# A graph-attention kernel: DMA transposes of the pair issued earlier, and masks made one tile further ahead

## The chip, the cores and the metric

The kernel runs on one NeuronCore of a Trainium2 chip. The metric is the device time of one execution in microseconds (us), lower is better. The median of three runs before the change is 249.43 us (249.34 to 249.51).

## The reference

Inputs are `x` (8 graphs of 1024 nodes with 128 features, float32), `adj` (8 x 1024 x 1024, int32; with these inputs an edge is 1 and no edge is 0) and four vectors `a_0` to `a_3` of 128. What the reference computes for one graph `h`, cut to what matters:

```python
e_k = leaky_relu(einsum('id,jd->ij', h * a_k, h), 0.2)
scores = where(adj == 1, e_0, -9e15)      # kinds 2, 3, 4 take e_1, e_2, e_3
alpha = softmax(scores, axis=-1)
out = layernorm(h + alpha @ h)            # over the 128 features, eps 1e-5
```

The kernel has a fast path for adjacencies of 0 and 1, and a general path that is taken only if a flag, worked out at the end, asks for it.

## The kernel before

The work is cut into 64 tiles `g` of 128 rows of one graph each; graph `b` holds tiles 8b to 8b+7 (T = 8). Every engine runs a program of its own, written out by hand as a loop over `g`, and the engines meet only in semaphores. Step `g` of each engine works on tiles a little ahead of `g`:

- SP (SyncE) issues the DMAs, in one queue: `load_adj` (L333, 512 KB for one tile, into one of six slots, once the mask six tiles before has been made), `load_x`, `load_squares` (x of the graph after the next in blocks of 32x32), `turn_x` (L474, the pair's two DMA transposes) and `store_out` (L364, the outputs of four tiles).
- POOL (GpSimd) turns an adjacency tile into a bf16 mask (`make_mask`, L492) and adds the mask of tile g+3 to `sloped` (`add_mask`, L504). Once in four tiles (a quad; Q = 4) it also works out 1/std and the shift of the layer norm for four tiles (L718, L727, L732, L735).
- PE (TensorE): `edges(g+3)` (L525, six matmuls of 512 columns into `ps_edge`, two slots), `transposes(g+1)` of the probabilities (L594; L621 for the last two tiles), `gather(g)` (L669, L671, L672, 24 matmuls with the transposed probabilities `pT_hi`, `pT_lo` and with `x_pair`). For tile 63 the mask is added by PE (L533) and not by POOL; so are the first three.
- ACT (ScalarE): `slope(g+3)` (L559), `split_high(g+1)` (L603), `exponentials(g+2)` (L581), and the final `normalise` of the tile seven before (L745).
- DVE (VectorE): `split_rest(g)` (L611), `residual(g-1)` (L685), statistics, and `merge(g+2)` (L571), which adds edges and sloped, takes the row minimum and frees the slot of `ps_edge` for the edges two tiles on.

The ring of one tile is edges, slope, add_mask, merge, and then the edges two tiles later.

Two operands of a graph are prepared during the graph before it. `hT` (slot b % 2) holds four parts of the transposed x in fp16: high, rest, and the same two scaled by a_0. ACT and DVE make them for both halves of the graph in the order high, rest (L417), scaled, scaled rest (L430); the rest of the second half is made in DVE's step 8b-5 and counted in `prep_rest_ready`, the last scaled rest in step 8b-4 and counted in `hT_ready`. `x_pair` (slot b % 2) is the same x the other way round, as gather wants it: two DMA transposes bring the parts high and rest of `hT` into it. The first gather of a graph, tile 8b, waits for both to land (`pair_landed`).

The code of the two helpers that the change concerns and of the loops that call them:

Of the kernel before, what the change touches and what calls it, by code (L numbers as in the profile page):

```python
# [28 lines left out]
WARM_UP = 7  # L29
WARM_GAP = 6  # L30
ADJ_SLOTS = 6
MASK_SLOTS = 6
X_SLOTS = 3
ROW_SLOTS = 3
Q = 4
# [9 lines left out]
def gnn_layer(nc, x, adj, a_all, out):  # L45
    B, N, D = x.shape
    T = N // P
# [4 lines left out]
    with ctx:  # L52
        def sb(name, shape, dt=F32):
            return ctx.enter_context(nc.sbuf_tensor(name, shape, dt))
# [4 lines left out]
        def sem(name):  # L59
            return ctx.enter_context(nc.semaphore(name))  # L60
# [50 lines left out]
        G = B * T  # L111
# [10 lines left out]
        adj_in = sb("adj_in", [P, ADJ_SLOTS, N], I32)  # L122
        mask = sb("mask", [P, MASK_SLOTS, N], BF16)
        ident_bf = sb("ident_bf", [P, P], BF16)
# [43 lines left out]
        prep_rest_ready = sem("prep_rest_ready")  # L168
        prep_scaled_ready = sem("prep_scaled_ready")
        hT_ready = sem("hT_ready")  # L170
# [157 lines left out]
        def load_adj(sp, g):  # L328
            if g >= ADJ_SLOTS:

                sp.wait_ge(mask_ready, g - ADJ_SLOTS + 1)
            s = g % ADJ_SLOTS
            sp.dma_start(adj_in[:, s, :], adjg[g]).then_inc(adj_loaded[s], 16)  # L333

        def load_first_half(eng, k):

            h = slice(k * Q, (k + 1) * Q)
            eng.dma_start(x_raw[:, 0, h, 0:D], xd[0, :, h, :]).then_inc(first_loaded[k], 16)

        def load_first_adj(eng, k):  # L340

            c = slice(k * BANK, (k + 1) * BANK)
            eng.dma_start(adj_in[:, 0, c], adjg[0][:, c]).then_inc(first_adj_loaded[k], 16)

        def load_x(sp, b):
            if b >= X_SLOTS:

                sp.wait_ge(y_ready, (b - X_SLOTS + 1) * T)
            s = b % X_SLOTS
            sp.dma_start(x_raw[:, s, :, 0:D], xd[b]).then_inc(x_loaded[s], 16)  # L350

        def load_squares(sp, b):

            if b >= 4:

                sp.wait_ge(turned_ready, 2 * (b - 3))
            for a in range(D // SQUARE):
                rows = slice(a * SQUARE, (a + 1) * SQUARE)
                sp.dma_start(x_squares[rows, b % 2, :].rearrange("r (m c) -> r m c", c=SQUARE),
                             x[b, :, rows].rearrange("(m r) c -> r m c", r=SQUARE)).then_inc(squares_loaded[b % 2], 16)  # L360

        def store_out(sp, i):
            sp.wait_ge(out_ready, i + 1)
            sp.dma_start(outq[i], y_out[:, i % 2, :, :]).then_inc(out_stored[i % 2], 16)  # L364
# [84 lines left out]
        def scale_first_x(pool):  # L449

            wait_x(pool, 0)
            pool.tensor_scalar(xs[:, :, :], x_raw[:, 0, :, 0:D], X_SCALE, 1.0, ALU.mult, ALU.mult).then_inc(xs_ready, 1)
# [13 lines left out]

        def turn_x(sp, b):

            sp.wait_ge(hT_ready, 2 * b + 2)
            if b >= 2:  # L470

                sp.wait_ge(pv_ready, (b - 1) * T)
            for part in range(2):
                sp.dma_start_transpose(x_pair[:, b % 2, :, (1 - part) * D:(2 - part) * D],  # L474
                                       hT[:, b % 2, part, :]).then_inc(pair_landed[b % 2], 16)

        def make_first_mask(pool, k):

            c = slice(k * BANK, (k + 1) * BANK)
            pool.wait_ge(first_adj_loaded[k], 16)  # L480
            return pool.tensor_scalar(mask[:, 0, c], adj_in[:, 0, c], -1.0, NO_EDGE, ALU.add, ALU.mult)

        def make_mask(pool, g):

            pool.wait_ge(adj_loaded[g % ADJ_SLOTS], 16 * (g // ADJ_SLOTS + (1 if g % ADJ_SLOTS else 0)))
            if g in range(MASK_SLOTS, MASK_SLOTS + PLAIN):

                pool.wait_ge(edges_ready, g - MASK_SLOTS + 1)
            if g >= MASK_SLOTS + PLAIN:

                pool.wait_ge(masked_ready, g - MASK_SLOTS - PLAIN + 1)
            pool.tensor_scalar(mask[:, g % MASK_SLOTS, :], adj_in[:, g % ADJ_SLOTS, :], -1.0, NO_EDGE,  # L492
                               ALU.add, ALU.mult).then_inc(mask_ready, 1)
# [263 lines left out]
        def needs_general(eng):  # L757

            eng.wait_ge(flag_ready, 1)
            return eng.value_load(fault_flag[0:1, 0:1]) != 0  # L760

        @block.sync
        def _(sp):
            sp.dma_start(a_0[:, :], a_all[0]).then_inc(a_0_loaded, 16)
            load_first_half(sp, 1)
            load_first_adj(sp, 1)
            for g in range(1, 4):
                load_adj(sp, g)
            load_x(sp, 1)
            for g in range(4, ADJ_SLOTS):  # L770
                load_adj(sp, g)
            load_x(sp, 2)
            for k in range(KINDS):
                sp.dma_start(a_cols[:, k:k + 1], a_all[k]).then_inc(a_loaded, 16)
            for g in range(ADJ_SLOTS, G):
                load_adj(sp, g)
                if g % T == 0 and g // T - 1 in range(1, B - 1):
                    turn_x(sp, g // T - 1)
                if g % T == 1 and g // T + 1 in range(2, B):
                    load_squares(sp, g // T + 1)  # L780
                if g % T == 4 and g // T + 1 in range(X_SLOTS, B):
                    load_x(sp, g // T + 1)
                if g % Q == 3 and g >= 5 * Q:
                    store_out(sp, g // Q - 5)
            turn_x(sp, B - 1)
            for i in range(QUADS - 5, QUADS - 1):
                store_out(sp, i)
            sp.wait_ge(out_ready, QUADS)
            sp.dma_start(outq[QUADS - 1][:, 0:2, :], y_out[:, 1, 0:2, :]).then_inc(last_stored[0], 16)
            sp.wait_ge(last_out_ready, 2)  # L790
            sp.dma_start(outq[QUADS - 1][:, 3, :], y_out[:, 1, 3, :]).then_inc(last_stored[2], 16)
            sp.wait_ge(out_stored[0], 16 * QUADS // 2)
            sp.wait_ge(out_stored[1], 16 * (QUADS // 2 - 1))
            general_needed = needs_general(sp)
            for k in range(3):
                sp.wait_ge(last_stored[k], 16)
            with sp.If(general_needed):
                general_sync(sp)

        @block.gpsimd  # L800
        def _(pool):
            pool.memset(ident[:, :], 0.0).then_inc(ident_zeroed, 1)
            pool.memset(power[:, :], -0.5)
            pool.memset(ones[:, :], 1.0)
            pool.wait_ge(ident_zeroed, 1)
            pool.affine_select(out=ident[:, :], in_=ident[:, :], compare_op=ALU.not_equal, fill=1.0, base=0,
                               pattern=[[-1, P]], channel_multiplier=1).then_inc(ident_ready, 1)
            pool.wait_ge(ident_ready, 1)
            pool.tensor_copy(ident_bf[:, :], ident[:, :]).then_inc(consts_ready, 1)
            pool.memset(x_pair[:, :, :, 2 * D:2 * D + 2], X_SCALE)  # L810
            pool.memset(x_raw[:, :, :, D:D + 1], 0.0)
            pool.memset(faults[:, 3 * G + 1:3 * G + 2], float(G)).then_inc(ones_ready, 1)
            scale_first_x(pool)
            make_first_mask(pool, 0)
            make_first_mask(pool, 1).then_inc(mask_ready, 1)
            make_mask(pool, 1)
            make_mask(pool, 2)
            for k in range(2):
                rest_first_x(pool, k)
            make_mask(pool, 3)  # L820
            make_mask(pool, 4)
            for g in range(G):
                if g % Q == 2 and g >= Q:
                    variances(pool, g - Q - 2, Q, variance_ready)
                    inverse_std(pool, g // Q - 1, g - Q - 2, Q)
                if g % Q == 3 and g >= Q:
                    shifts(pool, g // Q - 1, g - Q - 3, Q)
                if g + 3 < G - 1:
                    add_mask(pool, g + 3)
                if g + 5 < G:  # L830
                    make_mask(pool, g + 5)
            inverse_std(pool, QUADS - 1, G - Q, 2)
            shifts(pool, QUADS - 1, G - Q, 2)
            inverse_std(pool, QUADS, G - 2, 1)
            inverse_std(pool, QUADS + 1, G - 1, 1)
# [179 lines left out]
```

## Time and profile before

| | |
|---|---|
| median of three runs | 249.43 us (249.34 to 249.51) |
| profiled execution, its own time | 249.2 us |
| its span, first to last instruction | 247.4 us |
| mean granted TensorE clock | 0.995 |
| busy share PE, weight loads, DVE, ACT, POOL | 97%, 75%, 91%, 94%, 90% |
| mean DMA rate | 199 GB/s |

The span is one execution; the 1.8 us between span and time lie before the first and after the last instruction. A busy PE counts matmuls that overlap, with ends that are modelled, so its share does not say that it runs at its peak. What bounds a stage is read from what each engine waits for in it.

### The profile page before, as it was taken

What the parts mean: (1) busy time and instruction counts of PE and PEld (TensorE: products, weight loads), DVE (VectorE), ACT (ScalarE), POOL (GpSimd) and SP (SyncE); (2) the same over time, 40 slices, a digit from 0 to 9 for tenths busy, and PEclk for the clock granted to TensorE, in tenths of its full rate; (3) what the DMA queues carried; (4) which work ended last, traced back from release to release, by engine and by line L of the source; (5) the groups of instructions that cost most, each with busy time, mean ns of one, the idle gap of its engine ahead of it and who ended that gap; (6) DMA issues with size and microseconds to landing.
All of it is one profiled execution on the core that took longest, in us unless ns stands there. A gap on an engine that the chain in (4) does not pass through costs nothing.

```text
span 247.4 us, 6843 instructions
## 1 busy us (share of the span) xinstructions
PE 239.8 (97%) x2478; PEld 185.4 (75%) x2478; DVE 224.9 (91%) x540; ACT 231.6 (94%) x291; POOL 221.5 (90%) x205
## 2 busy tenths in 40 slices
PE   8999999999999999999999999999999999999982
PEld 3467877787788778778877877887788778778872
DVE  0669999999999999999998999999999998898896
ACT  2899989999999999999999999999999999999893
POOL 2949789999999999999999999999999999999723
PEclk9999999999999999999999999999999999999997
DMA  6999945997498956998499975899669554920104
GB/s 183 367 355 267 289 159 181 206 222 247 126 258 172 331 170 197 253 182 279 168 231 226 238 244 188 203 180 317 196 165 249 157 172 152 185 66 4 42 3 127
DMA packets 66673, 49.21 MB, mean 199 GB/s; under 512 B 41936, under 2 KB 58320, under 8 KB 66640
## 3 DMA queue, kind: packets, MB, share of 16 engines
q1 hardware_dynamic: 65824, 48.18, 72.8%
q10 hardware_dynamic: 816, 0.59, 0.8%
q8 instruction: 20, 0.33, 0.5%
q14 instruction: 13, 0.11, 0.1%
HBM read 40.90 MB, written 4.19 MB: 182 GB/s over the span
## 4 chain that ended last, share of the span: by engine, by line
issue 46%; POOL 46%; DMA 3%; DVE 2%; PE 1%; POOLq 1%; SPq 1%; ACT 0%
POOL mask L492 24%; POOL sloped L504 16%; DMA adj_in<-in_adj 3%; POOL std_inv L727 2%; POOL neg_mean L732 1%; POOL variance L718 1%; POOL x_pair L464 1%; POOL shift L735 1%; DVE pT_lo L636 0%; DVE pT_lo L611 0%; DVE neg_scores L571 0%; POOLq L52 0%; PE ps_out L669 0%; ACT pT_hi L630 0%; POOLq L503 0%
## 5 line engine op out<-in xcount | busy, mean ns | idle before, releaser
L504 POOL TENSOR_TENSOR sloped<-sloped,mask 128x1024 f32<-128x1024 f32 x60 | 128.2, 2137 | 7.3 <-ACT sloped L559 6.5
L525 PE MATMUL ps_edge<-hT 128*128 128x512 f16 x378 | 91.8, 379 | 0.2
L669 PE MATMUL ps_out<-x_pair,pT_hi 128*128 128x129 f16 x504 | 88.5, 220 | 0.5 <-DVE y L685 0.2
L672 PE MATMUL ps_out<-x_pair,pT_lo 128*128 128x129 f16 x504 | 88.5, 220 | 0.0
L671 PE MATMUL ps_out<-x_pair,pT_hi 128*128 128x128 f16 x504 | 88.4, 219 | 0.0
L611 DVE SCALAR_TENSOR_TENSOR pT_lo<-ps_trans,pT_hi 128x512 f16<-128x512 f32 x124 | 79.4, 681 | 7.7 <-ACT pT_hi L603 6.4
L571 DVE CUSTOM_DVE_ANT_0 neg_scores<-ps_edge,sloped 128x1024 f32<-128x1024 f32 x64 | 77.6, 1213 | 5.7 <-POOL sloped L504 3.6
L581 ACT ACTIVATE probs<-neg_scores,row_min 128x1024 f32<-128x1024 f32 x64 | 73.8, 1154 | 0.1
L559 ACT ACTIVATE sloped<-ps_edge 128x1024 f32<-128x1024 f32 x64 | 65.7, 1026 | 6.4 <-PE ps_edge L525 4.0
L594 PEld LDWEIGHTS ps_trans<-ident,probs 128*128 128x128 f32 x496 | 56.6, 141 | 15.6 <-ACT probs L581 8.1
L492 POOL TENSOR_SCALAR mask<-adj_in 128x1024 bf16<-128x1024 int32 x63 | 65.8, 1044 | 0.6 <-DMA adj_in<-in_adj 0.5
L594 PE MATMUL ps_trans<-ident,probs 128*128 128x128 f32 x496 | 65.1, 274 | 0.2
L603 ACT ACTIVATE pT_hi<-ps_trans 128x1024 f16<-128x1024 f32 x62 | 63.5, 1023 | 0.0
L525 PEld LDWEIGHTS ps_edge<-hT 128*128 128x128 f16 x378 | 34.3, 98 | 31.1 <-issue 1.0
L669 PEld LDWEIGHTS ps_out<-x_pair,pT_hi 128*128 128x128 f16 x504 | 49.3, 98 | 1.8 <-DMA x_pair<-hT 1.0
L671 PEld LDWEIGHTS ps_out<-x_pair,pT_hi 128*128 128x128 f16 x504 | 49.3, 98 | 0.6
L672 PEld LDWEIGHTS ps_out<-x_pair,pT_lo 128*128 128x128 f16 x504 | 49.3, 98 | 0.0
L745 ACT ACTIVATE y_out<-y,shift,std_inv 128x128 f32<-128x128 f32 x62 | 29.9, 491 | 0.8 <-DMA out<-y_out 0.8
L685 DVE SCALAR_TENSOR_TENSOR y<-x_raw,ps_out 128x129 f32<-128x129 f32 x63 | 21.7, 345 | 0.0
L727 POOL TENSOR_TENSOR std_inv<-variance,power 128x4 f32<-128x4 f32 (+2 forms) x18 | 17.2, 953 | 4.2 <-DVE variance L718 3.0
L691 DVE BATCH_NORM_STATS2 stats<-y 128x6 f32<-128x128 f32 x64 | 18.6, 290 | 0.1
L696 DVE BATCH_NORM_AGGREGATE mean_var<-stats 128x2 f32<-128x6 f32 x64 | 11.0, 172 | 0.0
(75 smaller groups left out, 119.0 us busy)
## 6 DMA issues: line engine op xcount, KB each, us to landing
adj_in<-in_adj SPq DMA_DIRECT2D x63, 512.0 KB, 4.3
out<-y_out SPq DMA_DIRECT2D x15, 256.0 KB, 4.4
x_raw<-in_x SPq DMA_DIRECT2D x7, 512.0 KB, 7.2
x_squares<-in_x SPq DMA_DIRECT2D x24, 128.0 KB, 5.0
x_raw<-in_x ACTq DMA_DIRECT2D x1, 256.0 KB, 3.7
x_raw<-in_x SPq DMA_DIRECT2D x1, 256.0 KB, 4.8
adj_in<-in_adj ACTq DMA_DIRECT2D x1, 256.0 KB, 4.6
adj_in<-in_adj SPq DMA_DIRECT2D x1, 256.0 KB, 5.6
```

Of the source, the lines that this page charges most:

```text
L492: pool.tensor_scalar(mask[:, g % MASK_SLOTS, :], adj_in[:, g % ADJ_SLOTS, :], -1.0, NO_EDGE, ALU.add, ALU.mult).then_inc(mask_ready, 1)
L504: pool.tensor_tensor(sloped[:, g % 2, c:N], sloped[:, g % 2, c:N], mask[:, g % MASK_SLOTS, c:N], ALU.add).then_inc(masked_ready, 1)
L525: last = pe.matmul(z[:, c:c + BANK], hT[:, b % 2, kind, rows], hT[:, b % 2, m, c:c + BANK], start=start, stop=stop)
L559: act.activation(sloped[:, g % 2, :], ps_edge[:, g % 2, :], ACT.Relu, scale=(1.0 - SLOPE) / SLOPE).then_inc(sloped_ready, 1)
L571: dve.tensor_tensor_reduce(out=neg_scores[:, g % ROW_SLOTS, :], in0=ps_edge[:, g % 2, :], in1=sloped[:, g % 2, :], scale=-1.0 / E_SCALE, s ...
L581: act.activation(probs[:, g % ROW_SLOTS, :], neg_scores[:, g % ROW_SLOTS, :], ACT.Exp, bias=row_min[:, g:g + 1], scale=-1.0).then_inc(prob ...
L594: last = pe.transpose(ps_trans[:, j, :], probs[:, g % ROW_SLOTS, j * P:(j + 1) * P], ident[:, :])
L603: act.activation(pT_hi[:, g % 2, :], ps_trans[:, :, :].rearrange("p t d -> p (t d)"), ACT.Copy, scale=P_SCALE).then_inc(hi_ready, 1)
L611: dve.scalar_tensor_tensor(pT_lo[:, g % 2, half], ps_trans[:, k * Q:(k + 1) * Q, :].rearrange("p t d -> p (t d)"), P_SCALE, pT_hi[:, g % 2 ...
L669: pe.matmul(place[:, 0:D + 1], pT_hi[:, g % 2, pj], x_pair[:, b % 2, j, D:2 * D + 1], start=(j == 0), stop=False)
L671: pe.matmul(place[:, 0:D], pT_hi[:, g % 2, pj], x_pair[:, b % 2, j, 0:D], start=False, stop=False)
L672: last = pe.matmul(place[:, 0:D + 1], pT_lo[:, g % 2, pj], x_pair[:, b % 2, j, D:2 * D + 1], start=False, stop=(j == T - 1))
```

## The change

Three things change. `turn_x` waits for `prep_rest_ready` (both high and both rest parts made, which are all that the transposes read) and no longer for `hT_ready` (all four parts). Its place in SP's queue for graphs 1 to 6 is behind the load of tile 8b+7 and no longer behind that of tile 8b+8. And POOL makes one more mask ahead of its loop, so that each step makes the mask of tile g+6 and not of tile g+5, with seven slots for masks in place of six.

```diff
-MASK_SLOTS = 6
+MASK_SLOTS = 7
...
         def turn_x(sp, b):
 
-            sp.wait_ge(hT_ready, 2 * b + 2)
+            sp.wait_ge(prep_rest_ready, 2 * b)
...
                 load_adj(sp, g)
-                if g % T == 0 and g // T - 1 in range(1, B - 1):
-                    turn_x(sp, g // T - 1)
+                if g % T == T - 1 and g // T in range(1, B - 1):
+                    turn_x(sp, g // T)
...
             make_mask(pool, 4)
+            make_mask(pool, 5)
             for g in range(G):
...
-                if g + 5 < G:
-                    make_mask(pool, g + 5)
+                if g + 6 < G:
+                    make_mask(pool, g + 6)
```

On SP, around the transposes of graph 2, stood before (the first row is the loads of tiles 21 to 23, the row behind the store that of tile 24, the one behind the transposes that of tile 25):

```order
L333 DMA adj_in<-in_adj 128x1024 [waits mask_ready] x3
L364 DMA out<-y_out 128x4x128 [waits out_ready]
L333 DMA adj_in<-in_adj 128x1024 [waits mask_ready]
L474 DMA_TRANSPOSE x_pair<-hT 128x8x128 [waits pv_ready,hT_ready]
L474 DMA_TRANSPOSE x_pair<-hT 128x8x128
L333 DMA adj_in<-in_adj 128x1024 [waits mask_ready]
L359 DMA x_squares<-in_x 32x32x32 [waits turned_ready]
```

and after the change, at the same place:

```order
L333 DMA adj_in<-in_adj 128x1024 [waits mask_ready] x3
L474 DMA_TRANSPOSE x_pair<-hT 128x8x128 [waits pv_ready,prep_rest_ready]
L474 DMA_TRANSPOSE x_pair<-hT 128x8x128
L364 DMA out<-y_out 128x4x128 [waits out_ready]
L333 DMA adj_in<-in_adj 128x1024 [waits mask_ready] x2
L359 DMA x_squares<-in_x 32x32x32 [waits turned_ready]
```

The transposes moved past one load and one store. The loads themselves wait for `mask_ready`, and since the masks are made one POOL step sooner, each of them may be issued one step sooner too.

On POOL, at the start of its loop, stood before (the third row is the mask of tile 3; the first add is that of tile 3, and the mask right behind it that of tile 5):

```order
L492 TENSOR_SCALAR mask<-adj_in 128x1024 [waits adj_loaded3]
L492 TENSOR_SCALAR mask<-adj_in 128x1024 [waits adj_loaded4]
L504 TENSOR_TENSOR sloped<-sloped,mask 128x1024 [waits mask_ready,sloped_ready]
L492 TENSOR_SCALAR mask<-adj_in 128x1024 [waits adj_loaded5]
L504 TENSOR_TENSOR sloped<-sloped,mask 128x1024 [waits mask_ready,sloped_ready]
```

and after the change:

```order
L492 TENSOR_SCALAR mask<-adj_in 128x1024 [waits adj_loaded3]
L492 TENSOR_SCALAR mask<-adj_in 128x1024 [waits adj_loaded4]
L492 TENSOR_SCALAR mask<-adj_in 128x1024 [waits adj_loaded5]
L504 TENSOR_TENSOR sloped<-sloped,mask 128x1024 [waits mask_ready,sloped_ready]
L492 TENSOR_SCALAR mask<-adj_in 128x1024 [waits adj_loaded0]
```

The mask of tile 5 moved ahead of the first add, and every later mask up by one place; at the other end of the loop, between the adds of tiles 61 and 62, no mask is left. The number of instructions on every engine is the same, and so are the sizes of all transfers.

## Rows read from the trace of the kernel before

**Rows 1.** The page, busy time of each engine and share of the span.

```profile
PE 239.8 (97%) x2478; PEld 185.4 (75%) x2478; DVE 224.9 (91%) x540; ACT 231.6 (94%) x291; POOL 221.5 (90%) x205
```

**Rows 2.** The page, the chain that ended last, by engine.

```profile
issue 46%; POOL 46%; DMA 3%; DVE 2%; PE 1%; POOLq 1%; SPq 1%; ACT 0%
```

**Rows 3.** POOL's timeline: start us, us, engine, line, operation; adds that open quads.

```profile
41.25 2.13 POOL L504 TENSOR_TENSOR sloped<-sloped,mask 128x1024 f32<-128x1024 f32 x1
...
69.98 2.14 POOL L504 TENSOR_TENSOR sloped<-sloped,mask 128x1024 f32<-128x1024 f32 x1
...
84.20 2.14 POOL L504 TENSOR_TENSOR sloped<-sloped,mask 128x1024 f32<-128x1024 f32 x1
...
98.63 2.13 POOL L504 TENSOR_TENSOR sloped<-sloped,mask 128x1024 f32<-128x1024 f32 x1
...
113.03 2.13 POOL L504 TENSOR_TENSOR sloped<-sloped,mask 128x1024 f32<-128x1024 f32 x1
...
227.86 2.13 POOL L504 TENSOR_TENSOR sloped<-sloped,mask 128x1024 f32<-128x1024 f32 x1
```

**Rows 4.** The waits over the whole span, one row: total, times, longest.

```profile
PEld ps_out L669 <- DMA x_pair<-hT: 1.0, 3, 0.4
```

**Rows 5.** Timeline of the weight loads, first gathers of graphs 1, 3, 5.

```profile
47.27 0.10 PEld L669 LDWEIGHTS ps_out<-x_pair,pT_hi 128*128 128x128 f16 x1 [0.36 <-DMA x_pair<-hT]
...
104.67 0.10 PEld L669 LDWEIGHTS ps_out<-x_pair,pT_hi 128*128 128x128 f16 x1 [0.37 <-DMA x_pair<-hT]
...
162.23 0.10 PEld L669 LDWEIGHTS ps_out<-x_pair,pT_hi 128*128 128x128 f16 x1 [0.29 <-DMA x_pair<-hT]
```

**Rows 6.** POOL's timeline, two adds with idle time before them (tiles 24, 34).

```profile
94.25 2.13 POOL L504 TENSOR_TENSOR sloped<-sloped,mask 128x1024 f32<-128x1024 f32 x1 [0.18 <-ACT sloped L559]
...
131.23 2.14 POOL L504 TENSOR_TENSOR sloped<-sloped,mask 128x1024 f32<-128x1024 f32 x1 [0.19 <-issue]
```

**Rows 7.** SP's timeline, the transposes of graph 3.

```profile
97.85 3.24 SPq L474 DMA_TRANSPOSE x_pair<-hT  x2
```

**Rows 8.** Timelines of DVE (graph 3's last rest) and POOL (mask in step 19).

```profile
84.09 0.69 DVE L417 SCALAR_TENSOR_TENSOR hT<-ps_prep,hT 128x512 f16<-128x512 f32 x1
```

```profile
89.91 1.05 POOL L492 TENSOR_SCALAR mask<-adj_in 128x1024 bf16<-128x1024 int32 x1
```

**Rows 9.** Issue to landing over the span: L474 transposes first, L333 loads second.

```profile
DMA to landing us min/median/max: 3.3/4.7/5.9
```

```profile
DMA to landing us min/median/max: 3.1/4.3/10.1
```

**Rows 10.** POOL's timeline at the start: masks 3 and 4, first add.

```profile
13.12 2.20 POOL L492 TENSOR_SCALAR mask<-adj_in 128x1024 bf16<-128x1024 int32 x2
18.54 2.14 POOL L504 TENSOR_TENSOR sloped<-sloped,mask 128x1024 f32<-128x1024 f32 x1 [3.23 <-ACT sloped L559]
```

**Rows 11.** DMA issues between 7.1 and 13.7 us: tile 5 (issued 7.10), tile 6 (13.23).

```profile
adj_in<-in_adj SPq DMA_DIRECT2D x1, 512.0 KB, 8.4
```

```profile
adj_in<-in_adj SPq DMA_DIRECT2D x1, 512.0 KB, 5.6
```

**Rows 12.** Timelines of the end: POOL's last add, ACT's, DVE's, PE's.

```profile
231.46 2.14 POOL L504 TENSOR_TENSOR sloped<-sloped,mask 128x1024 f32<-128x1024 f32 x1
```

```profile
229.34 1.03 ACT L559 ACTIVATE sloped<-ps_edge 128x1024 f32<-128x1024 f32 x1 [0.17 <-PE ps_edge L525]
...
233.33 1.03 ACT L559 ACTIVATE sloped<-ps_edge 128x1024 f32<-128x1024 f32 x1 [0.50 <-PE ps_edge L533]
```

```profile
233.64 1.23 DVE L571 CUSTOM_DVE_ANT_0 neg_scores<-ps_edge,sloped 128x1024 f32<-128x1024 f32 x1 [0.38 <-POOL sloped L504]
```

```profile
227.85 1.46 PE L525 MATMUL ps_edge<-hT 128*128 128x512 f16 x6
...
231.41 1.45 PE L525 MATMUL ps_edge<-hT 128*128 128x512 f16 x6
...
236.36 1.09 PE L621 MATMUL ps_edge<-ident,probs 128*128 128x128 f32 x8 [0.84 <-ACT probs L581]
237.62 0.22 PE L669 MATMUL ps_out<-x_pair,pT_hi 128*128 128x129 f16 x1 [0.17 <-DVE y L685]
```

## The prediction

> **What bounds the kernel now.** I read the page's busy shares first, then the chain that ended last, then POOL's timeline, then the waits. The shares alone don't decide: four engines stand at 90% or more [rows 1]. The chain does: 46% of it is POOL, 46% is "issue" (POOL's own instructions following each other without a wait), and everything else is 8% [rows 2]. In the timeline the reader sees what that means. From the add of tile 9 at 41.25 us to that of tile 61 at 227.86 lie 13 quads, 186.61 us, 14.35 us each [rows 3]. One quad without a gap, 69.98 to 84.20, takes 14.22 us; I take this as POOL's own work for four tiles (four adds, four masks, the small operations of the layer norm), since nothing stood idle in it. So of the 186.6 us, 13 x 14.22 = 184.9 are work of POOL and only 1.75 us are gaps. That is all that can be had in this stretch without taking work off POOL, and neither edit takes any off: masks and adds are as many as before.
>
> PE is the runner-up, very near: at the end its edges follow each other at 231.41 - 227.85 = 3.56 us [rows 12], or 14.24 for four tiles. So PE has next to nothing to give either, and a PE stall shows up at POOL only in part.
>
> **What the earlier transposes are worth.** PE waits for the pair three times, 1.0 us in all [rows 4]: 0.36, 0.37 and 0.29 us at the first gathers of graphs 1, 3 and 5 [rows 5]. Graphs 2, 4, 6 and 7 don't wait. The quad of POOL around the stall of graph 3 runs from 98.63 to 113.03, 14.40 us and 0.18 longer than the clean quad [rows 3]. A stall of 0.37 on PE thus costs 0.18 at POOL, and 0.19 lies in slack. Taking 0.19 off each stall, I expect 0.17 + 0.18 + 0.10 = **0.45 us** on the path, if the transposes land in time.
>
> Do they? For graph 3 they were issued at 97.85 [rows 7]. After the change they stand behind the load of tile 31, which waits for the mask of tile 25; that mask now takes the slot of POOL's step 19, 89.91 + 1.05 = 90.96 [rows 8]. The load's issue takes a third of a microsecond, so the transposes go out at about 91.4, 6.4 us sooner. Their new wait is met: the rest of the second half was done at 84.09 + 0.69 = 84.78 [rows 8]. So is the other one, that the graph before last has been gathered (nine PE steps before 104.67). The second transpose is issued about 1.6 us behind the first (half of 3.24, [rows 7]) and lands at most 5.9 us later [rows 9]: 91.4 + 1.6 + 5.9 = 98.9, and PE asks at 104.67 - 0.37 = 104.3. The margin is 5 us; the relaxed wait by itself gives nothing, as both semaphores were long there, and the place in the queue together with the earlier masks gives all of it.
>
> What is queued behind them on SP: one store and the load of tile 32, held up by the 3.24 us of issue. The load would go out near 95.5, and its mask is made seven POOL steps behind that of tile 25, near 89.9 + 7 x 3.59 = 115.0. Even with the slowest landing, 10.1 us [rows 9], that leaves 9 us. The store empties one of two output buffers, which ACT fills again a quad later. Both cost nothing.
>
> **What the mask ahead is worth at the start.** Masks 3 and 4 end at 13.12 + 2.20 = 15.32, and the first add waits for ACT until 18.54, idle for 3.23 us [rows 10]. Tile 5 was issued at 7.10 and lands 8.4 us later, at 15.5 [rows 11]; its mask runs from 15.5 to 16.6, all inside the idle time: cost nothing, with 1.9 us to spare. The mask of tile 6 is then due behind the first add, at 18.54 + 2.14 = 20.68, and its load landed at 13.23 + 5.6 = 18.8 [rows 11]: 1.9 us to spare. If that cover were gone, each microsecond of lateness would first eat POOL's small waits for ACT up to 40 us, so I take zero here; the bounds are 0 and, were tile 6 to land as late as the slowest load (10.1 us, at 23.3), 2.6 us less the waits that absorb it, at most +1.5.
>
> **And at the end.** Every step in between still has one add and one mask, so POOL's pace is unchanged. Between the adds of tiles 61 and 62 a mask of about 1.01 us falls away: the add of tile 62 could start at 231.46 - 1.01 = 230.45, and ACT has its operand ready at 229.34 + 1.03 = 230.37 [rows 12]. But what follows isn't POOL's any more. DVE stood idle for only 0.38 us before the merge of that tile, at 233.64, so 0.38 of the 1.01 can be passed on. Behind DVE stands PE: its transposes of tile 62 wait for ACT's exponentials until 236.36, which ACT couldn't start sooner, as it had just run the slope of tile 63 (233.33) and the split behind it. Only the next gather, at 237.62 with 0.17 us idle for DVE, can move up. I take **0.17 us**; bounds 0 and 0.38.
>
> The Trainium skill (Perfetto Trace Analysis, "Identifying the Most-Contended Engine") says that matmul occupancy is a poor measure of TensorE's headroom and that the share of weight loads is better. By that, 75% would leave PE a quarter of its time, nothing at the end would be PE's, and the gain there would be the 0.38; the distance of 3.56 us from edges to edges with no idle row between them says otherwise, and the sum goes by the rows.
>
> **The sum.** 0.45 + 0 + 0.17 = 0.62 us off the profiled execution, span 247.4 to 246.8, its time 249.2 to 248.6. The median of the runs is 0.23 above the profiled execution, and the same step gives 249.43 - 0.62 = 248.8 us, 0.25% faster. A measurement of this kernel can tell about 0.2% (0.5 us) from no change, so this stands just beyond it.
>
> **The rivals.**
> *The stall goes and its gap stays.* POOL also shows gaps where no DMA is waited for: 0.18 us before tile 24, for ACT [rows 6]. If the pace from one quad's opening add round the ring (merge, edges, slope) to the fourth add sets such gaps, they could remain in the quads of graphs 1, 3 and 5 too. For it: such gaps stand in most quads in which hT is prepared. Against it: the quad 69.98 to 84.20 holds the first gather of graph 2, has the same work, no stall and no gap. Then only the end gains: 249.43 - 0.17 = 249.3.
>
> *More goes than the stalls.* One quad has a gap of 0.19 us put down to issue, at 131.23, in the stretch in which graph 4's transposes are in flight [rows 6]. If their traffic is its cause, it may vanish with them (0.2), and the end may give its 0.38: 0.45 + 0.38 + 0.2 = 1.03, or 248.4.
>
> *Slower: the transposes hurt where they now lie.* They move from the quad in which graph 8b begins into the one before, where ACT and DVE prepare hT and POOL already has gaps. If each of the six moved pairs brought a stall of 0.19 us to POOL like that at 131.23, in quads with no slack, that is 6 x 0.19 = 1.14, and net +0.5: 249.95. It decides from about the fourth stall on. Against it: of seven pairs before, one shows such a gap.
> The Trainium skill (DMA: Bandwidth & Descriptors, "Queues, rings and completion order") says that each DMA engine takes up the descriptors of a ring in order, so that a load issued right behind a transpose stands behind it. By this rule the loads of tiles 32 and on land later than now; the 9 us of spare worked out above cover it, and the time would stay the forecast's.
>
> **How the numbers follow.** Forecast 0.50; gap stays 0.27; more goes 0.10; slower 0.13, into which I count a late tile 6 at the start. The likeliest gives 248.8. The range reaches down to just beyond "more goes" (248.4, by another 0.2 as the gaps left in the 1.75 us could shrink when PE comes earlier) and up past "gap stays" (249.3) to where half the stalls of the slower case would bring it, 249.7: 248.2 to 249.7. Of the forecast's 0.50 I put 0.40 beyond 0.5 us and 0.10 short of it. Faster: 0.40 + 0.10 = 0.50. Same: 0.10 + 0.27 = 0.37. Slower: 0.13.
>
> **What the profile after would show.** The transposes of graph 3 near 91.4 us; no wait of PE for x_pair; quads of 14.22 us in place of those at 41.25, 98.63 and 156; the mask of tile 5 done by 16.6 and the first add still at 18.5; the add of tile 62 right behind the shift, and the merge of tile 62 without an idle time of 0.38. I am wrong if quads 9, 25 and 41 keep their length without the stall, if new idle times of POOL stand in the quads in which the transposes now fly, or if POOL waits for a load at 20.7.

## The result, and the profile after

The changed kernel takes 249.19 us (median of 21 runs, 248.86 to 249.59), against 249.81 (median of 21 runs beside it, 249.11 to 251.81) before. The ratio is 0.9967, 95% interval 0.9954 to 0.998, so it is faster by about 0.3% (the medians alone give 0.25%), a little beyond what this measurement can tell from no change. The two profiled executions differ by less: span 247.1 against 247.4 us.

The page after: busy time of each engine, then the chain that ended last.

```profile
PE 239.5 (97%) x2476; PEld 185.2 (75%) x2478; DVE 224.6 (91%) x540; ACT 231.8 (94%) x291; POOL 221.4 (90%) x205
...
PE 42%; POOL 28%; issue 20%; ACT 4%; DVE 2%; DMA 2%; POOLq 1%; another core or an unknown queue 0%; SPq 0%; ACTq 0%
```

The shares are those of [rows 1], but the chain is not that of [rows 2]: it now runs over PE for 42% of the span. That 0.3 us of span change it so much suggests that two chains of nearly the same length lie side by side, over POOL and over PE; the page shows only the one that ended last.

SP's timeline after, the transposes of graph 3, and from the same run POOL's adds of tiles 9, 12, 13, 16, 17, 25, 28, 29 and 61 (start us, us, engine, line, operation, idle time before it and who ended it):

```profile
91.29 3.54 SPq L474 DMA_TRANSPOSE x_pair<-hT  x2
```

```profile
41.20 2.13 POOL L504 TENSOR_TENSOR sloped<-sloped,mask 128x1024 f32<-128x1024 f32 x1
...
51.03 2.15 POOL L504 TENSOR_TENSOR sloped<-sloped,mask 128x1024 f32<-128x1024 f32 x1
55.43 2.14 POOL L504 TENSOR_TENSOR sloped<-sloped,mask 128x1024 f32<-128x1024 f32 x1
...
65.47 2.14 POOL L504 TENSOR_TENSOR sloped<-sloped,mask 128x1024 f32<-128x1024 f32 x1 [0.18 <-ACT sloped L559]
69.86 2.13 POOL L504 TENSOR_TENSOR sloped<-sloped,mask 128x1024 f32<-128x1024 f32 x1
...
98.50 2.13 POOL L504 TENSOR_TENSOR sloped<-sloped,mask 128x1024 f32<-128x1024 f32 x1
...
108.33 2.14 POOL L504 TENSOR_TENSOR sloped<-sloped,mask 128x1024 f32<-128x1024 f32 x1
112.72 2.14 POOL L504 TENSOR_TENSOR sloped<-sloped,mask 128x1024 f32<-128x1024 f32 x1
...
227.68 2.14 POOL L504 TENSOR_TENSOR sloped<-sloped,mask 128x1024 f32<-128x1024 f32 x1
```

The transposes go out 6.6 us sooner than in [rows 7], and the trace after holds no wait of PE for x_pair; the three of [rows 5] are gone. The quads that held a stall are clean: 41.20 to 55.43 is 14.23 us, 98.50 to 112.72 is 14.22 us (14.40 in [rows 3]). Yet the add of tile 61 is only 0.18 us sooner than in [rows 3], and 0.05 of that was there at tile 9. Of the 0.45 us, 0.13 arrived. The same adds of tiles 15, 16 and 17 before:

```profile
62.36 2.13 POOL L504 TENSOR_TENSOR sloped<-sloped,mask 128x1024 f32<-128x1024 f32 x1
65.60 2.14 POOL L504 TENSOR_TENSOR sloped<-sloped,mask 128x1024 f32<-128x1024 f32 x1
69.98 2.14 POOL L504 TENSOR_TENSOR sloped<-sloped,mask 128x1024 f32<-128x1024 f32 x1
```

Tile 13 was 0.21 us sooner than before, tile 16 only 0.13: POOL came sooner and waited longer. The timeline of the weight loads over the stalled stretch shows why, first before, then after (edges of tiles 12, 13, 14, transposes behind the first two):

```profile
48.59 1.02 PEld L525 LDWEIGHTS ps_edge<-hT 128*128 128x128 f16 x6
49.72 1.01 PEld L594 LDWEIGHTS ps_trans<-ident,probs 128*128 128x128 f32 x8
52.11 1.02 PEld L525 LDWEIGHTS ps_edge<-hT 128*128 128x128 f16 x6
53.24 1.01 PEld L594 LDWEIGHTS ps_trans<-ident,probs 128*128 128x128 f32 x8
55.63 1.02 PEld L525 LDWEIGHTS ps_edge<-hT 128*128 128x128 f16 x6
```

```profile
48.34 0.99 PEld L525 LDWEIGHTS ps_edge<-hT 128*128 128x128 f16 x6
49.65 0.90 PEld L594 LDWEIGHTS ps_trans<-ident,probs 128*128 128x128 f32 x8 [0.33 <-ACT probs L581]
51.93 1.02 PEld L525 LDWEIGHTS ps_edge<-hT 128*128 128x128 f16 x6
53.13 0.95 PEld L594 LDWEIGHTS ps_trans<-ident,probs 128*128 128x128 f32 x8 [0.19 <-ACT probs L581]
55.52 1.01 PEld L525 LDWEIGHTS ps_edge<-hT 128*128 128x128 f16 x6
```

Before, PE stalled for the pair and then ran without a wait, edges 3.52 us apart. After, it waits for the probabilities instead, 0.33 and 0.19 us, and its lead falls from 0.25 us at the edges of tile 12 to 0.11 at those of tile 14. The probabilities come no sooner because DVE's merges come no sooner, and these stand there without an idle time in both traces (tile 12, before and after):

```profile
54.23 1.21 DVE L571 CUSTOM_DVE_ANT_0 neg_scores<-ps_edge,sloped 128x1024 f32<-128x1024 f32 x1
```

```profile
54.19 1.21 DVE L571 CUSTOM_DVE_ANT_0 neg_scores<-ps_edge,sloped 128x1024 f32<-128x1024 f32 x1
```

The 0.04 us between them, the same as at tiles 10 and 11, is the head start of 0.05 from the beginning of the run. Over the whole stretch the adds gain 0.17, 0.19 and 0.11 us at tiles 12, 28 and 44, and give back 0.08, 0.05 and 0.13 at tiles 16, 32 and 48.

Another 0.07 us goes at tile 34, where before an idle time of 0.19 us was put down to issue [rows 6]. After, that add has none, but the shift just ahead of it has one (POOL's timeline after):

```profile
130.25 0.20 POOL L732 TENSOR_SCALAR neg_mean<-mean_var 128x4 f32<-128x4 f32 x1
130.90 0.20 POOL L735 TENSOR_TENSOR shift<-neg_mean,std_inv 128x4 f32<-128x4 f32 x1 [0.45 <-POOL neg_mean L732]
```

With the masks ahead, one more instruction stands before this place in POOL's program, and the gap has moved by one instruction.

At the end the timelines after read (DVE's merges of tiles 62 and 63, PE's transposes of tile 62):

```profile
232.99 1.21 DVE L571 CUSTOM_DVE_ANT_0 neg_scores<-ps_edge,sloped 128x1024 f32<-128x1024 f32 x1
...
234.21 1.23 DVE L571 CUSTOM_DVE_ANT_0 neg_scores<-ps_edge,sloped 128x1024 f32<-128x1024 f32 x1
```

```profile
236.18 1.09 PE L621 MATMUL ps_edge<-ident,probs 128*128 128x128 f32 x8 [0.84 <-ACT probs L581]
```

The merge has lost its idle time and starts 0.65 us sooner than in [rows 12]; PE's transposes of tile 62 are 0.18 sooner, which is the head start of tile 61, with the same 0.84 us of waiting; the gather behind them starts at 237.10 and not at 237.62, its wait for DVE gone. The span ends 0.34 us sooner (DVE's last instruction at 245.44 and not 245.78), so the end itself gave 0.16.

So the profiles account for 0.3 us, and the medians for 0.6. The rest lies in how the runs scatter. Of the kernel before, 10 of the 21 runs are above 249.9 us and the highest is at 251.81; of the changed kernel none is, the highest is at 249.59. The lowest runs differ by 0.25 us, about as the profiles do. What the scatter comes from was the main question for the experiments.

### The profile page after: what moved, and what is told of

It is laid out like the page before. It is cut to its first block, busy times and chain, and to the rows that moved or that the text cites. A ratio compares the mean times of both kernels' runs of the same rounds, so it can differ in the third digit from the quotient of the medians.

```text
span 247.1 us, 6840 instructions
## 1 busy us (share of the span) xinstructions
PE 239.5 (97%) x2476; PEld 185.2 (75%) x2478; DVE 224.6 (91%) x540; ACT 231.8 (94%) x291; POOL 221.4 (90%) x205
## 4 chain that ended last, share of the span: by engine, by line
PE 42%; POOL 28%; issue 20%; ACT 4%; DVE 2%; DMA 2%; POOLq 1%; another core or an unknown queue 0%; SPq 0%; ACTq 0%
PE ps_edge L525 15%; POOL sloped L504 13%; POOL mask L492 12%; PE ps_trans L594 10%; PE ps_out L669 5%; PE ps_out L672 5%; PE ps_out L671 5%; DMA x_raw<-in_x 2%; ACT probs L581 1%; POOL std_inv L727 1%; ACT sloped L559 1%; DVE pT_lo L636 1%; POOL neg_mean L732 1%; PE ps_edge L542 1%; PE ps_out L843 1%
```

## The experiments

Each was run beside the kernel before, 12 times or, where said, 6. A ratio is to the kernel before in the same group of runs, whose median was 249.89 us beside the four kernels up to the old wait, 249.81 beside the next four and 250.41 beside the last two.

**The pair's edits alone.**

```diff
-            sp.wait_ge(hT_ready, 2 * b + 2)
+            sp.wait_ge(prep_rest_ready, 2 * b)
...
-                if g % T == 0 and g // T - 1 in range(1, B - 1):
-                    turn_x(sp, g // T - 1)
+                if g % T == T - 1 and g // T in range(1, B - 1):
+                    turn_x(sp, g // T)
```

> Only the two edits of the pair (its wait and its place behind the load of tile 8b+7), masks as before. Theory A (the gain is that the pair lands with microseconds to spare, so that PE never waits for it, neither by 0.3 us in a good run nor by more in a bad one): transposes of graph 3 near 94.5 us, no wait of PE for x_pair, POOL's add of tile 61 about as in the changed kernel (0.1 to 0.2 sooner than before), the end 0.15 us longer than the changed kernel's, runs as little scattered as the changed kernel's (249.0 to 249.6), ratio 0.997 to 0.998. Rival B (the gain is the masks made ahead): ratio 1.000 and runs scattered as before.

Measured: 249.17 us (248.96 to 249.50), ratio 0.9955 (0.9933 to 0.9977). Transposes of graph 3 at 94.40, no wait for x_pair, add of tile 61 at 227.62, span 247.2. None of 12 runs above 249.9; of the 35 of the kernel before beside this group, 17 are, up to 252.76. That is theory A, though the ratio is below its range of 0.997 to 0.998, as those of the masks alone and of the old wait are below theirs; the kernel before had its longest executions beside this group.

**The masks alone.**

```diff
-MASK_SLOTS = 6
+MASK_SLOTS = 7
...
+            make_mask(pool, 5)
...
-                if g + 5 < G:
-                    make_mask(pool, g + 5)
+                if g + 6 < G:
+                    make_mask(pool, g + 6)
```

> Only the masks one tile ahead in seven slots, the pair's wait and place as before. Since each load waits for a mask, the whole queue of SP moves one POOL step sooner and the transposes with it: graph 3's near 94.5 us and not 97.85. Theory A: that is enough as well, no wait of PE for x_pair, narrow scatter, and with the mask gone from the end the time is the changed kernel's, ratio 0.9965 to 0.9975. Rival (the pair's own edit is needed): the stalls of 0.3 to 0.4 us at graphs 1, 3, 5 are still there and the ratio is 0.999 to 1.000.

Measured: 248.92 us (248.81 to 249.54), ratio 0.9961 (0.9945 to 0.9977). Transposes of graph 3 at 94.51, no wait for x_pair. Either half of the change is enough: each moves the pair by one POOL step, and one step is more than it needs. Together they move it two steps and gain no more.

**The masks ahead, SP's queue held back.** The masks as above, and

```diff
-                sp.wait_ge(mask_ready, g - ADJ_SLOTS + 1)
+                sp.wait_ge(mask_ready, g - ADJ_SLOTS + 2)
```

> Masks one tile ahead, but each load of an adjacency tile waits for one mask more than in the changed kernel, so that SP's queue and the transposes keep their old times (graph 3's near 97.8 us). Theory A: PE's three waits for x_pair come back, 1.0 us in all, the runs scatter upwards as before (up to 250 or 251), and only the end gains its 0.15 us: ratio 0.999 to 1.000. Rival B (the masks in themselves are the gain): ratio 0.9965 to 0.998, as in the changed kernel.

Measured: 250.66 us (249.27 to 251.38), ratio 1.0018 (0.9996 to 1.004); 9 of 12 runs above 249.9. The stalls are back and with them the scatter, as theory A has it; the ratio is a little above its range. This profiled execution (span 249.2) was one of the long ones, so that it shows what makes an execution of this kernel long. Its waits, then its timelines of SP, weight loads and POOL at graph 5:

```profile
PEld ps_out L669 <- DMA x_pair<-hT: 2.6, 3, 1.6
```

```profile
156.15 4.42 SPq L474 DMA_TRANSPOSE x_pair<-hT  x2
```

```profile
164.14 0.10 PEld L669 LDWEIGHTS ps_out<-x_pair,pT_hi 128*128 128x128 f16 x1 [1.56 <-DMA x_pair<-hT]
```

```profile
168.12 2.13 POOL L504 TENSOR_TENSOR sloped<-sloped,mask 128x1024 f32<-128x1024 f32 x1 [1.31 <-ACT sloped L559]
```

The issue of the pair took 4.42 us (3.19 at the same place before), PE stood for 1.56 us (0.29 at the same place in [rows 5]), and POOL's add of tile 44 for 1.31 behind it. Against the kernel before, the adds were 0.68 us late at tile 43 (0.26 of it from the start of the run and 0.31 from a stall at graph 1), 1.92 at tile 44, and still 1.90 at tile 61: of so large a stall nearly nothing is given back. No execution of the kernel before above 249.9 us was profiled, so that the same cause there is concluded from these kernels together, and not seen in its own trace.

**The old wait in the new place.** The changed kernel with `hT_ready` in `turn_x`:

```diff
-            sp.wait_ge(prep_rest_ready, 2 * b)
+            sp.wait_ge(hT_ready, 2 * b + 2)
```

> The changed kernel, but the transposes wait for all four parts of hT again (hT_ready). By my reading hT_ready of graph 3 is there at 88.2 us and the queue reaches the transposes at 91.3, and so in every graph: the relaxed wait does nothing, same issue times within 0.1 us, ratio 0.9965 to 0.9975. Rival (the relaxed wait is what frees SP): transposes later than 91.3 by some us, or the gain smaller.

Measured: 249.04 us (248.87 to 249.62), ratio 0.9957 (0.9933 to 0.998). This run began 0.37 us later than the changed kernel's (its first add stands at 18.86 and not 18.49), and its transposes of graph 3 stand at 91.66 and not 91.29, the same 0.37. The relaxed wait does nothing.

**One small DMA more ahead of the pair.**

```diff
                 if g % T == 0 and g // T - 1 in range(1, B - 1):
+                    sp.dma_start(a_cols[:, 0:1], a_all[0]).then_inc(a_loaded, 16)
                     turn_x(sp, g // T - 1)
```

> The kernel before with one more small DMA (one column of 128 values, already in place) issued ahead of each of the six pairs of graphs 1 to 6; four such issues took 4.8 us at the start, so that the transposes go out about 1.2 us later. Theory A (the pair lands at the very moment at which PE asks for it, so that every later microsecond is paid): waits of PE for x_pair at graphs 1, 3, 5 of about 0.35 + 1.2 = 1.55 us and shorter ones at 2, 4 and 6, POOL's add of tile 61 later by 3 x 1.2 + 3 x 0.9, about 6 us; ratio 1.015 to 1.03. Rival C (the 1.2 us is hidden, the scatter of the kernel before has another cause): ratio 0.998 to 1.003.

Measured: 250.16 us (249.55 to 251.31), ratio 1.0014 (0.9989 to 1.0039); 9 of 12 runs above 249.9. The ratio lies in rival C's range and far below theory A's, but it decides between neither, since the delay of 1.2 us that both start from did not come about. SP's timeline at graph 3, the stall there, and the waits over the span:

```profile
97.96 0.43 SPq L778 DMA_DIRECT2D a_cols<-in_a  x1
98.49 2.60 SPq L474 DMA_TRANSPOSE x_pair<-hT  x2
```

```profile
104.91 0.10 PEld L669 LDWEIGHTS ps_out<-x_pair,pT_hi 128*128 128x128 f16 x1 [0.45 <-DMA x_pair<-hT]
```

```profile
PEld ps_out L669 <- DMA x_pair<-hT: 1.4, 3, 0.6
```

The small DMA took 0.43 us, not 1.2. At graph 3 the pair's issue began 0.64 us later and was 0.64 us shorter: it ends at 101.09 us here and at 97.85 + 3.24 = 101.09 in [rows 7], and at graph 1 it ends alike too (43.56 and 43.57). So there the issue does not set the pace of the pair; it looks as if it were held until something else is through. At graphs 2, 4 and 6, which have no stall, it ended 0.5 to 0.7 us later than before. The delay was too small to price a late landing, but the waits rose from 1.0 to 1.4 us and the lowest run to 249.55.

**The load behind the pair.** The kernel before, the pair ahead of the load of tile 8b+8 and not behind it, with the load's wait first:

```diff
             for g in range(ADJ_SLOTS, G):
-                load_adj(sp, g)
                 if g % T == 0 and g // T - 1 in range(1, B - 1):
+                    sp.wait_ge(mask_ready, g - ADJ_SLOTS + 1)
                     turn_x(sp, g // T - 1)
+                load_adj(sp, g)
```

> The kernel before with each pair issued ahead of the load of tile 8b+8 and not behind it, but still only once the mask that this load waits for is made: the pair goes out 0.4 us sooner and the 512 KB load behind it. The Trainium skill (DMA: Bandwidth & Descriptors, queues, rings and completion order) says that each engine takes the descriptors of a ring in order; then the pair no longer stands behind 512 KB and should land 1 us or more sooner than now: no stall in the profile and little scatter, ratio 0.996 to 0.998. If only the 0.4 us of issue counts: stalls of 0.3 gone, scatter smaller but there, ratio 0.998 to 0.9995.

Measured: 249.17 us (249.05 to 249.60), ratio 0.9968 (0.9946 to 0.999), none of 12 runs above 249.9, no wait for x_pair. SP at graph 3, and issue to landing of all 14 transposes, first here and then in the changed kernel (before in [rows 9]):

```profile
97.57 2.62 SPq L474 DMA_TRANSPOSE x_pair<-hT  x2
```

```profile
DMA to landing us min/median/max: 3.1/3.4/5.6
```

```profile
DMA to landing us min/median/max: 3.8/4.3/6.4
```

Issued only 0.28 us sooner, the pair is issued in 2.62 us and not 3.24, and the median from issue to landing falls from 4.7 to 3.4 us. So the pair was late because it stood behind 512 KB in the same queue, and swapping two neighbours gives the whole effect of the change except the 0.16 us at the end. These are two ways to the same end: in the changed kernel the pair still stands behind a load and takes 4.3 us to land (4.9 with its edits alone, 4.7 with the masks alone), but it starts one or two POOL steps sooner; here it starts when it did and lands faster.

**The changed kernel once more**, in one group with the small DMA, the load behind and the evened masks:

> The changed kernel itself, beside the other kernels of this group on the same chip: ratio 0.9955 to 0.9975, runs of 248.8 to 249.6, while the kernel before runs upwards of 250 in a third of its executions.

Measured: 249.01 us (248.97 to 249.57), ratio 0.9969 (0.9947 to 0.999); the kernel before has 14 of 29 runs above 249.9, half and not a third, and this one none of 12.

**Masks spread more evenly.** The changed kernel, six runs, with

```diff
-                if g + 6 < G:
+                if g + 6 < G and not (g % Q == 1 and g >= Q):
                     make_mask(pool, g + 6)
+                if g % Q == 0 and g >= Q and g + 7 < G:
+                    make_mask(pool, g + 7)
```

> The changed kernel with POOL's masks spread otherwise from tile 4 on: in the step ahead of the layer norm's operations (1.3 us in front of the opening add of a quad) no mask is made, and two in the step before it. POOL's work per quad stays 14.2 us. If the idle times of 0.17 us that still stand before the adds of tiles 16, 24, 32, 40, 48 and 56 come from the opening add being late, they vanish: 0.9965 x 249.8 less 0.5 to 1.0 us, ratio 0.993 to 0.996. Rival: the two masks in a row only move the late add by one place, and the ratio is 0.996 to 1.000.

Measured: 247.65 us (247.60 to 248.03), ratio 0.9915 (0.9882 to 0.9948), more than expected. POOL's adds of tiles 16, 17 and 61 (changed kernel: 65.47, 69.86, 227.68), and DVE's wait for POOL between 40 and 225 us:

```profile
66.09 2.15 POOL L504 TENSOR_TENSOR sloped<-sloped,mask 128x1024 f32<-128x1024 f32 x1
69.47 2.13 POOL L504 TENSOR_TENSOR sloped<-sloped,mask 128x1024 f32<-128x1024 f32 x1
...
226.30 2.15 POOL L504 TENSOR_TENSOR sloped<-sloped,mask 128x1024 f32<-128x1024 f32 x1
```

```profile
DVE neg_scores L571 <- POOL sloped L504: 0.5, 2, 0.3
```

In the changed kernel that wait is 3.0 us in 9 times. The fourth add of a quad is later, the opening one sooner, and POOL's waits for ACT in that stretch are gone (1.2 us in 6 times in the changed kernel). Of its 13 quads ten take 14.20 to 14.26 us, where in the changed kernel seven take 14.41 or more. The add of tile 61 is 1.38 us sooner, 0.33 of it from before tile 9. My reading is that the ring paid for the lateness of the opening add; the forecast from it came true in kind, and the rival, that the gap only moves, did not.

**The negated mean in a gap.** The last version, and then the changed kernel, each with `neg_mean` (L732) made between the variance and 1/std, six runs each:

```diff
                     variances(pool, g - Q - 2, Q, variance_ready)
+                    negate_means(pool, g - Q - 2, Q)
                     inverse_std(pool, g // Q - 1, g - Q - 2, Q)
```

> The changed kernel with the masks evened as in the run before this one, and with the negated mean of a quad made between the variance and 1/std instead of ahead of the shift. On POOL neg_mean takes 0.2 us and the shift starts 0.34 us after it; the variance and 1/std stand 0.28 us apart, so that neg_mean fits between them. Theory: POOL's quad falls from 14.2 to about 13.9 us, below PE's 4 x 3.52 = 14.1, and PE becomes the bound: quads of 14.1, 0.1 to 0.15 us less for each of 13, time 246.0 (245.5 to 247), ratio 0.984 to 0.988. Rival: the small operations wait for each other all the same and POOL's quad stays 14.2: 247.6, ratio 0.991 to 0.992.

> The changed kernel with only the negated mean moved, masks not evened. The opening add of each quad is as late as before, or 0.05 to 0.1 us later, so that the idle times before the adds of tiles 16, 24, 32, 40, 48, 56 stay or grow by what POOL saves: quads no shorter than 14.1 to 14.2, ratio to the kernel before 0.992 to 0.997. If POOL's work alone set the pace, the full 0.3 us a quad would be gained: ratio below 0.985.

Measured: with the masks evened 247.61 us (247.42 to 248.24), ratio 0.9897 (0.9872 to 0.9922), span 245.6 against 245.9; without, 247.98 (247.92 to 248.31), ratio 0.9906 (0.9883 to 0.9929). The first fell short of its forecast of 246.0 us and came out at the time that its rival gave, but not for the rival's reason: the small operations did fit, POOL lost a third of a microsecond a quad, and it waits for ACT instead, where the evened version had no such wait (between 40 and 225 us):

```profile
POOL sloped L504 <- ACT sloped L559: 3.1, 7, 0.5
```

Its quads alternate, 14.38 to 14.46 us and 14.03 to 14.07, the last 14.14. Six of the seven waits stand in the long ones, so that the forecast of 14.1 holds for the others only. Its median is within 0.04 us of the evened version's, though from another group of runs; the two are the best kernels of this study. The second gained more than I expected, though 0.4 us less than the first, with POOL's waits for ACT grown to 0.41 us at the places where they were 0.17.

## Why the prediction was right in size, and where its steps were not

**The place and its margin: right.** Transposes near 91.4 forecast, 91.29 measured; no wait for x_pair; loads and store behind them cost nothing; the new wait was met long before, and the experiment with the old one shows that relaxing it does nothing. I gave the gain to the queue's place together with the earlier masks. The runs say: to either.

**0.45 us on the path: mis-sized.** That is the term that failed. The quads shortened by what I worked out (0.17, 0.19 and 0.11 us at tiles 12, 28 and 44), but 0.13 us of it was left at tile 61. I had named PE as the runner-up, but the sum counted every gap closed at POOL as time won. DVE's merges scarcely moved, PE traded its wait for the pair for waits for the probabilities, and at the next quad POOL waited longer for ACT. My check on a stalled quad against a clean one was sound for the quad and said nothing of the one after it. The first rival, that the gap stays, was wrong for the quads themselves and nearer the truth for the sum: it had nothing there, I had 0.45, and 0.13 came.

**The start: right.** The mask of tile 5 ran from 15.74 to 16.78 us (forecast 15.5 to 16.6), the first add stood at 18.49, and POOL didn't wait for tile 6.

**The end: right in size.** 0.17 forecast, 0.34 - 0.18 = 0.16 measured, and the 1.01 us that left POOL came to nothing beyond that, as PE's transposes of tile 62 waited for the same exponentials. The path was less tidy than forecast: the gather behind them moved up by 0.34 us beyond the head start and not by 0.17, and half of it was lost behind.

**What was missing.** By the profiled executions the gain is 0.3 us and not 0.62. The medians give 0.62 (249.81 to 249.19) because the runs of the kernel before reach far above its profiled execution of 249.2 us: 48 of all its 96 runs are above 249.9, and none of the 81 of the five kernels in which the pair lands in time and POOL's work is not spread otherwise (the changed one, measured twice, the pair alone, the masks alone, the old wait, the load behind). I read three stalls of 0.3 us as a fixed cost. They were the near edge of an event that varies: in one execution 0.36, 0.37 and 0.29 us, in another (of the kernel with the queue held) up to 1.56, of which 1.2 stayed to the end. That the scatter comes from the pair's landing is shown from both sides: it vanishes whether the pair goes out sooner by its own edit, by the masks, or with the load put behind it, and it is there when the masks are ahead but the queue is held. Why the landing differs from one execution to the next with the same transfers in the same order stays open. The sum hit the difference of the medians with two errors of opposite sign: 0.3 us too much for the executions that run well, and nothing for those that run long. That is luck. The forecast time of 248.8 us was 0.4 below the measured 249.19, since the three runs it started from (249.43) were good ones, and taken by itself 249.19 lies nearer the 249.3 of the rival in which the gap stays.

**The range.** Its upper end, 249.7, does not follow from the reason given for it: half the stalls of the slower case are 3 x 0.19 = 0.57 us, which gives 249.4 from the forecast and 249.8 from the rival. The result lies in the range either way.

**The rule on ring order.** I used it only for the loads behind the pair, where it changed nothing. The row to see was the other way round: the pair itself stood behind a load of 512 KB, and with that load behind it the median landing went from 4.7 to 3.4 us. The Trainium skill (DMA: Bandwidth & Descriptors, "Queues, rings and completion order") says that each DMA engine consumes the descriptors of a ring in their order; the trace agrees, with the 1.3 us by which the pair landed faster.

**The slower rival, and the case in which more goes.** Both rested on the gap of 0.19 us at tile 34 being the transposes' doing. It is not. It stands before the add of tile 34 in the kernel before, with the pair's edits alone, with the load behind and with the small DMA, and one instruction sooner, before the shift, in the changed kernel and with the masks held: it follows POOL's instructions and not the time at which transposes fly. More than its place in the program counts, though: in the two kernels with the negated mean moved, the shift and the add of tile 34 have no such gap. The Trainium skill (Runtime: NRT & Kernel Launch, "Instruction fetch mechanics") says that an engine's instructions are fetched in blocks by DMA, mostly hidden; a gap that keeps its place in the program would agree with that, but no run here shows a fetch as its cause.

## What to carry to other kernels

A wait of a few tenths for a DMA in one profile can be a sign that the transfer lands on the edge; look at how the runs scatter before pricing it, since the long runs may be that wait at its worst, and buy it margin. Here one POOL step (3.4 us) was enough, and so was putting the large load behind it (out 0.3 us sooner, and landed in 1.3 us less). Where four engines stand at 90% or more, a gap closed on one of them counts only after following it through the next round of the ring. And with equal work on such an engine, its spread matters: evening out the work ahead of each handover gave more beyond the change (247.65 us against 249.01, 0.5%) than the change itself.

## What the runs showed of the hardware

The issue of a transpose pair isn't of fixed length. At graphs 1 to 6 it took 3.2 to 3.7 us in the kernel before, behind a load of 512 KB; with that load put behind it 2.6 to 2.9 at graphs 1 to 5, but 3.9 at graph 6; and 4.4 once in the long execution. With a small DMA put ahead of it, it ended at the same time at graphs 1 and 3. At the start of the kernel four issues of 0.5 KB took 4.8 us, and the same issue 0.43 us in mid-run. So the duration of an issue on SP is not its own cost alone; that the rest is what the queue still holds is my reading, and no run here varies that by itself.
